# The low half of a GRU's state on VectorE instead of GpSimd, in a graph network on eight cores

## What was changed

The subtraction that makes hT_lo is issued by VectorE: for steps 2 to 7 right behind the low part of u of the step before, for step 0 behind `first_state(X)`, and for step 1 behind `qz` of step 0. GpSimd's eight such calls, and their waits, are gone from its program; the order of what remains there is as it was.

```diff
@@ VectorE, in step(q)
                 nc.vector.tensor_tensor(uT_lo[:], b_u[:], uT_hi[:].bitcast(F32), ALU.subtract)\
                     .then_inc(u_lo_ready, 1)
+                if 2 <= q + 1 < STEPS:
+                    split_hT(q + 1)
                 for piece in after_u:
                     piece()
@@ VectorE
+            def split_hT(q):
+                layer, s = graph_of(q)
+                if layer == 0:
+                    dve.wait_ge(hT_ready, s + 1)
+                dve.wait_ge(hT_hi_ready, q + 1)
+                nc.vector.tensor_tensor(hT_lo[s][:], hT[s][:], hT_hi[s][:].bitcast(F32), ALU.subtract)\
+                    .then_inc(hT_lo_ready, 1)
@@ VectorE's program
             first_state(X)
+            split_hT(0)
             split_wg(0)
             biases()
             half_masks()
             step(0, after_u=[lambda: l0_res(Y, 0), lambda: l0_res(Y, 1), lambda: norm_l0(Y, 0)],
-                 after_t=[lambda: norm_l0(Y, 1), lambda: first_state(Y)],
+                 after_t=[lambda: norm_l0(Y, 1), lambda: first_state(Y)], after_q=[lambda: split_hT(1)],
                  last=[lambda: split_wg(1)])
@@ GpSimd's program
             split_wh(0)
-            split_hT(0)
             split_a(Y, 0)
             inverse_std("l0", Y, 0)
             inverse_std("l0", Y, 1)
             for t in range(1, NT):
                 split_a(Y, t)
             for q in range(1, L):
-                split_hT(q)
                 split_wh(q)
-            split_hT(4)
             scaled_bias(X)
-            split_hT(5)
             scaled_bias(Y)
-            for q in range(6, STEPS):
-                split_hT(q)
             inverse_std("gru", X, 0)
```

More of the change, by code:

```diff
@@ L1136, in split_wh @@
                                         ALU.subtract).then_inc(wh_lo_ready, 1)
[L1138 to L1144, removed]
             for s in GRAPHS:
```

## The program it belongs to

```python
def _L1_gnn_ref(x, adj, mask, weight, w_ih, w_hh, b_ih, b_hh):
    h = x
    for i in range(L):
        hw = jnp.einsum('bnc,cd->bnd', h, weight[i])
        m = jnp.einsum('bjn,bjd->bnd', adj, hw)
        h = _gru_cell(m, h, w_ih[i], w_hh[i], b_ih[i], b_hh[i])
    return h * mask[:, :, None]
# _gru_cell: gx = m @ w_ih.T + b_ih; gh = h @ w_hh.T + b_hh; each split into r, z, n
#   r = sigmoid(xr + hr); z = sigmoid(xz + hz); n = tanh(xn + r * hn); h = (1 - z) * n + z * h

x = _layernorm(x + _L0_gnn_ref(...))   # degree-normalised aggregation, linear, relu
x = _layernorm(x + _L1_gnn_ref(...))   # the GRU above
x = _layernorm(x + _L2_gnn_ref(...))   # masked attention
x = _layernorm(x + _L3_gnn_ref(...))   # normalised aggregation, linear
```

## The kernel as it stood

| | before |
|---|---|
| time, median of 3 runs | 134.95 us |
| the profiled execution's own time | 135.36 us |
| its span on the slowest core | 133.6 us (cores 130.6 to 133.6) |
| PE busy | 114.2 us (85%) |
| DVE busy | 95.5 us (71%) |
| ACT busy | 73.9 us (55%) |
| POOL busy | 56.1 us (42%) |
| hT_lo on POOL, 8 ops | 10.7 us |

### One profiled run, no edit

The page is one execution under the profiler, slowest core; times in us unless marked ns, Lnnn a source line. Parts: engine busy times, 40 slices in busy tenths (PEclk is TensorE's granted clock), DMA queues, the critical chain, the costliest instruction groups (busy, mean ns, idle before and its releaser), DMA issues.

```text
span 133.6 us, 1808 instructions; the slowest of 8 cores (130.6 to 133.6 us)
## 1 busy us (share of the span) xinstructions
PE 114.2 (85%) x558; PEld 93.6 (70%) x558; DVE 95.5 (71%) x278; ACT 73.9 (55%) x151; POOL 56.1 (42%) x75
## 2 busy tenths in 40 slices
PE   0552997989999999999999999999999588999900
PEld 0441886868798787878788888888868476798700
DVE  0365754852888999998494867667999878784981
ACT  3372828885438564775647666555238749212251
POOL 3160707625596623304806330210393694621431
PEclk9997579999999999999999999999999999999996
DMA  3989970000000000000000000000000000000022
GB/s 77 255 210 261 406 222 10 0 0 5 2 0 0 0 0 5 0 0 0 0 0 0 7 0 0 0 0 0 0 2 5 0 0 0 0 0 0 0 74 85
DMA packets 3753, 5.43 MB, mean 41 GB/s; under 512 B 928, under 2 KB 2080, under 8 KB 3744
## 3 DMA queue, kind: packets, MB, share of 16 engines
q1 hardware_dynamic: 3744, 5.33, 13.6%
HBM read 4.80 MB, written 0.52 MB: 40 GB/s over the span
## 4 chain that ended last, share of the span: by engine, by line
PE 65%; DVE 17%; DMA 7%; issue 3%; SPq 2%; POOL 2%; POOLq 1%; ACT 0%; DVEq 0%
DMA a_raw_y<-in_adj 7%; PE b_u L350 6%; PE b_u L352 6%; PE b_u L351 5%; PE b_agg L300 4%; PE b_t L344 3%; PE b_r L351 3%; PE b_r L352 3%; PE b_r L350 3%; PE b_z L351 2%; PE b_z L350 2%; PE b_z L352 2%; PE b_r L300 2%; DVE stats_x L729 2%; PE b_xn L300 2%
## 5 line engine op out<-in xcount | busy, mean ns | idle before, releaser
L1110 POOL TENSOR_TENSOR rstd_x<-ve_x,exps 128x2 f32<-128x2 f32 x8 | 6.2, 769 | 16.0 <-DVE ve_x L737 10.4
L1143 POOL TENSOR_TENSOR hT_lo_y<-hT_y,hT_hi_y 128x512 fp32r<-128x512 f32 x4 | 5.5, 1378 | 13.2 <-ACT hT_hi_y L576 11.9
L1110 POOL TENSOR_TENSOR rstd_y<-ve_y,exps 128x2 f32<-128x2 f32 x8 | 5.7, 716 | 11.8 <-DVE ve_y L737 6.1
L621 ACT ACTIVATE uT_hi<-b_u 128x512 fp32r<-128x512 f32 x8 | 4.8, 598 | 9.4 <-PE b_u L352 9.4
L634 ACT ACTIVATE rg<-b_r,half_b 128x512 f32<-128x512 f32 x8 | 5.5, 688 | 7.7 <-PE b_r L352 7.7
L1143 POOL TENSOR_TENSOR hT_lo_x<-hT_x,hT_hi_x 128x512 fp32r<-128x512 f32 x4 | 5.2, 1292 | 9.9 <-ACT hT_hi_x L576 7.3
L845 DVE SCALAR_TENSOR_TENSOR rg<-rg,hb 128x512 f32<-128x512 f32 x8 | 6.5, 817 | 3.5 <-ACT rg L634 3.5
L834 DVE TENSOR_TENSOR uT_lo<-b_u,uT_hi 128x512 fp32r<-128x512 f32 x8 | 5.5, 689 | 4.6 <-ACT uT_hi L621 4.6
L1135 POOL TENSOR_TENSOR wh_lo<-whht,wh_hi 128x384 fp32r<-128x384 f32 x4 | 4.7, 1170 | 8.5 <-ACT wh_hi L551 8.5
L639 ACT ACTIVATE zg<-b_z,half_b 128x512 f32<-128x512 f32 x8 | 5.5, 688 | 4.7 <-PE b_z L352 4.7
L644 ACT ACTIVATE ng<-rg,bih 128x512 f32<-128x512 f32 x8 | 5.8, 725 | 2.8 <-DVE rg L850 2.6
(11 more groups left out here) (353 smaller groups left out, 384.3 us busy)
## 6 DMA issues: line engine op xcount, KB each, us to landing
a_raw_x<-in_adj SPq DMA_DIRECT2D x4, 256.0 KB, 4.5
a_raw_y<-in_adj SPq DMA_DIRECT2D x4, 256.0 KB, 9.2
wiht<-in_wiht SPq DMA_DIRECT2D x1, 768.0 KB, 10.0
whht<-in_whht SPq DMA_DIRECT2D x1, 768.0 KB, 9.6
x_x<-in_x SPq DMA_DIRECT2D x1, 256.0 KB, 6.5
x_y<-in_x SPq DMA_DIRECT2D x1, 256.0 KB, 9.5
w1t<-in_w1t SPq DMA_DIRECT2D x1, 256.0 KB, 9.0
out<-xo_x SPq DMA_DIRECT2D x2, 128.0 KB, 2.5
```

Of the source, the lines that this page charges most:

```text
L1110: nc.gpsimd.tensor_tensor(rstd[s][:, ts], ve[s][:, ts], exps[:, NT:NT + HT], ALU.pow)\
L1143: nc.gpsimd.tensor_tensor(hT_lo[s][:], hT[s][:], hT_hi[s][:].bitcast(F32), ALU.subtract)\
```

## Timing with the edit

The kernel now needs 0.86% more time.

The changed kernel takes 136.49 us (median of 22 runs) against 135.24 us of the kernel before (median of 22 runs). The ratio is 1.0086, 95% interval 1.0061 to 1.0112: slower by 1.16 us (0.82 to 1.51). The first three runs of the kernel before had a median of 134.95 us, 0.29 us under that of all 22. The ratio is the number to go by: it is taken from the fast runs alone, which is why it gives 1.16 us where the two medians are 1.25 apart.

The account below looks back on a forecast made before the run. The prediction took the GRU's eight steps to be bound by TensorE, busy without a gap. It summed 134.95 - 0.2 (step 0's freed state ops) + 0.15 (later start of step 0) to about 134.9 us, range 134.2 to 135.5.

Parts of the forecast that it names:

- Who makes the low half ends no wait: Steps: the state's lower half is wanted only in the next step's gate products, so moving its making ends no wait.
- 0.69 us on VectorE falls into idle time, and in the full steps the mask loses its wait: Later steps: 0.69 us fits 1.15 us idle; steps 1 and 2: low half plus mask 1.77 us instead of 2.33.
- 0.1 to 0.3 us back in step 0: End of step 0: last state ops freed from one collision, giving TensorE's turn of the state 0.1 to 0.3 us.
- GpSimd splits the adjacency early, over hn_lo_x at 27.92 us, at 0.1 to 0.25 us: Start of step 0: early split delays hn_lo_x by 0.25 us, TensorE follows by 0.1 to 0.25; 0.15 in the sum.
- Slower if VectorE isn't relieved: Steps 1 and 2: 0.69 us each becomes TensorE's wait, plus 0.25 at the start: 136.6 us; over 1% slower, chance 0.08.
- The base: Time of the kernel before from which the forecast's sum started: 134.95 us.

## Review

### Why the prediction missed

The forecast was 134.9 us, no change, range 134.2 to 135.5; measured were 136.49 us against 135.24, slower by 1.16 us (ratio 1.0086, interval 1.0061 to 1.0112). A change within 1% had been given a chance of 0.87, and 0.86% is that, though the interval reaches over 1%; the time is outside the range.

The main cause: GpSimd runs its ops in the program's order. The low part of x's first state waited there 2.60 us for ScalarE and kept the ops behind it back. With it gone, the next op, a split of an adjacency tile of 1.26 us, ran at 26.60 us instead of 30.74, and VectorE's normalisation of x, which TensorE was waiting for, stood still until it had ended: 2.23 us instead of 1.27. Step 0 began 0.97 us later. With one wait that puts the split back, and everything else of the change kept, the kernel took 135.16 us (ratio 0.9976, 0.9935 to 1.0017); with the split alone moved early in the kernel before, 136.64 us (1.0104, 1.0069 to 1.0138).

Point by point:

- "Who makes the low half ends no wait": right. TensorE was busy without a gap in steps 1 and 2 (8.70 of 8.70 us each), as before. With the early split held back and the low halves still on VectorE, the kernel took 135.16 us, no more than the kernel before.
- "0.69 us on VectorE falls into idle time, and in the full steps the mask loses its wait": right in mechanism. The op took 0.68 us; the mask took 1.22 us where it took 2.33 beside GpSimd's op. The forecast had 1.08 us for the mask, which was the time that it still took once GpSimd's op had ended; started afresh it takes 0.14 us more. The low half and the mask together took 1.81 us (1.77 forecast), still well under 2.33. The Trainium skill, page VectorE: DVE Perf Modes, section on the perf-mode tier table, has 1227 ns for such an op over 2048 fp32 values; the trace agrees with 1.21 and 1.22 us.
- "0.1 to 0.3 us back in step 0": right, near the low end. From step 0's first matmul to step 2's it is 21.32 us instead of 21.43 (medians of the cores), all of it in step 1, which took 8.82 us and now takes 8.71. TensorE shows as busy all through that step in both kernels, so a full busy row can hide 0.1 us. TensorE's turn of x's new state began 0.06 us behind that state before (45.73 against 45.67) and 0.50 us behind it after (46.36 against 45.86), so it no longer waits for it. One op of x's new state, behind `qz` at the end of step 0, took 0.68 us instead of 1.51:

```profile
42.05 1.64 POOL L1143 TENSOR_TENSOR hT_lo_y<-hT_y,hT_hi_y 128x512 fp32r<-128x512 f32 x1 [1.25 <-ACT hT_y L571]
42.74 1.51 DVE L861 SCALAR_TENSOR_TENSOR ng<-zg,ng 128x512 f32<-128x512 f32 x1 [0.20 <-ACT ng L644]
```

  (the kernel before), and in the kernel after:

```profile
43.15 0.68 DVE L878 TENSOR_TENSOR hT_lo_y<-hT_y,hT_hi_y 128x512 fp32r<-128x512 f32 x1
43.75 0.68 DVE L863 SCALAR_TENSOR_TENSOR ng<-zg,ng 128x512 f32<-128x512 f32 x1
```

- "GpSimd splits the adjacency early, over hn_lo_x at 27.92 us, at 0.1 to 0.25 us": the step that failed, the term of 0.15 us at the start. The early split was seen, and its time too, but it was set against the wrong victim. At 26.9 us, where the split was forecast to start, VectorE was still in the normalisation of x (25.95 to 27.22 us, 1.27 us for a pair whose twin just ahead took 0.60). The split held that pair's second op, which took 1.30 us instead of 0.33, and step 0 began 0.97 us later, not 0.15. hn_lo_x was not lengthened at all (0.69 us both times); it only came later.
- "Slower if VectorE isn't relieved": a slowdown came, but not on that path; with the split held back the added work in the steps costs nothing. That this path's 136.6 us is near the measured 136.49 is chance.
- The base: 134.95 us was the median of three runs, 135.24 that of 22, so 0.29 us of the 1.59 between 134.9 and 136.49 is not the change.

The Trainium skill, page SBUF — State Buffer, section on who interferes with whom, says that VectorE and GpSimd arbitrate for one pair of ports, that a VectorE op in a two-port mode (a scalar op on fp32 can be one), or one with two SBUF inputs beside a GpSimd op that reads SBUF, takes part, and that the second to issue is blocked until the first has finished. The traces agree: the pair's second op began at 26.65 us, the split at 26.60, and it was the op that waited. With 256 columns of GpSimd's work on unrelated data beside it, the pair took 1.70 us; with the split 2.23; with neither, but with GpSimd's split of the weights (wh_lo) that ran ahead of both, 1.27; and with nothing beside it 0.60. In the two cases with an op behind wh_lo the pair ended 0.08 or 0.09 us behind that op. That the ports are the cause is the page's account; the runs show the standstill, and that it needs no shared data.

What stays open: the trace's own difference, 106.64 - 105.76 = 0.88 us from x's last variance to the start of the last normalisation, lies below the measured 1.16, within its interval (0.82 to 1.51). With the split moved early in the kernel before it was 0.95 us by the trace and 1.4 by the ratio, with both collisions at the start taken away 0.52 and 1.0 us faster, with 256 columns more of GpSimd's work 0.38 and 0.2. Each lies in its interval, and no run shows whether more than scatter is behind the differences.

### What to carry to other kernels

Taking an op out of an in-order queue also takes out its waits: list what stood behind it, when each may start now, and every op of the neighbouring engine that is running at that time, not only the one nearest to it. An op that takes about twice as long as its twin (here 1.27 against 0.60 us) may already be in a collision: look at what the other engine runs beside it. In this kernel that was where one more op hurt and where well-placed waits helped. Two waits on GpSimd, one that holds its split of the weights until x is normalised and one that holds its split of the adjacency until the low part of x is made, made the changed kernel 134.02 us against 135.3 of the kernel before (ratio 0.9928, 0.9885 to 0.9970).

### What the runs showed of the hardware

- A VectorE op that is held by a GpSimd op ends a little sooner behind it than its own length. An op of 128x128 (0.34 us alone) ended 0.08 to 0.09 us behind GpSimd's op, whether that was 256, 384 or 512 columns wide; the low part of x (0.69 us alone) ended 0.55 us behind it (27.25 against 26.70), the mask (1.22 us alone) 1.08 us behind it (57.06 against 55.98). So a collision costs GpSimd's remaining time less 0.26 us for the short op and 0.14 us for the two longer ones (0.69 us more of GpSimd cost the pair 0.43).
- It goes both ways: the same split of an adjacency tile took 1.26 us when it ran first and 1.80 us when it began 0.04 us behind a VectorE subtraction of 128x512.
- The lengths repeat to 0.02 us on all eight cores: the pair took 1.26 to 1.27 us before, 2.23 to 2.24 after, 1.69 to 1.70 with 256 columns more of GpSimd's work and 0.60 with nothing beside it. The time of the whole kernel scatters by over 1 us. The variance that x's normalisation waits for already comes at 22.13 to 24.94 us on the eight cores of one execution; whether that is the source of the scatter is not shown.
